# q and k in two float32r parts in the partitions' halves: a score matmul of 34 rows and a maxima matmul of 32 rows

### Which function is being tuned?

```python
def attention(x, Wq, Wk, bk, Wv, Wo, bo):      # b=4, s=1024, 16 heads of 8
    q = split_heads(x @ Wq.T)
    k = split_heads(x @ Wk.T + bk)
    v = split_heads(x @ Wv.T)
    scores = einsum('bhqd,bhkd->bhqk', q, k) * (1 / sqrt(8))
    attn = softmax(scores, axis=-1)
    return merge_heads(einsum('bhqk,bhkd->bhqd', attn, v)) @ Wo.T + bo

h = layernorm(x) * (1 + ca) + sa
x = x + ga * attention(h, ...)
h = layernorm(x) * (1 + cb) + sb
x = x + gb * fp4_linear(silu(fp4_linear(h, w_gate)) * fp4_linear(h, w_up), w_down)
```

### What does the change do?

q and k are held in two parts of type float32r (4 bytes) instead of three of bf16. The four products of parts make 32 rows. Heads 0 and 1 of a step lie in partitions 0 to 63, heads 2 and 3 in partitions 64 to 127; in each half rows 0 to 31 hold the products and rows 32 and 33 the shift. So a score matmul contracts 34 rows and a maxima matmul 32. For r = 0 and 1 the scores are of the lower half and the maxima of the upper one, for r = 2 and 3 the other way round. The middle part, its copies on VectorE and ScalarE and its subtraction on GpSimd go; q is written to HBM once instead of three times; a step is loaded by 13 DMAs instead of 5, and the shift rows by 4 instead of 2. Two scratch tiles of the rounding (xq2, hq2) are dropped, the result written in place.

```diff
-PARTS = 3
+PARTS = 2
 ROWS = PARTS * PARTS * HD
-SHIFT = 96
+MROWS = ROWS
+SHIFT = MROWS
 SROWS = SHIFT + 2
+HALF = 64
 MLEAD = 11
 PLEAD = 12
 SLOTS = 4
 FIRST_WRITES = ((0, 4), (4, 2), (6, 2), (8, 4))
-WRITES = 16 * 5
+WRITES = 16 * 3
+LOADS = 16 * 13
...
-        qkr = sb("qkr", [P, SLOTS, 2, P])
-        parts = sb("parts", [P, 2, PARTS, PLEAD, P], BF16)
+        parts = sb("parts", [P, 2, PARTS, PLEAD, P], F32R)
...
-        kop = sb("kop", [P, NG, NR, S], BF16)
-        qop = sb("qop", [P, NG, NR, CH], BF16)
+        kop = sb("kop", [P, NG, NR // 2, S], F32R)
+        qop = sb("qop", [P, NG, NR // 2, CH], F32R)
...
+        def mx_of(hg, r):
+
+            return (2 if r < 2 else 0) + hg // QT, hg % QT
...
-                k, q = (parts[:, m, :, slots].rearrange("p s n t -> p s (n t)") for m in (1, 0))
+                k, q = (parts[:, m, :, slots].bitcast(F32).rearrange("p s n t -> p s (n t)") for m in (1, 0))
                 sp.dma_start(kparts_d[:, :, cols].rearrange("s p t -> p s t"), k).then_inc(written, 16)
-                for m in range(PARTS):
-                    sp.dma_start(qparts_d[:, m, :, cols].rearrange("s p t -> p s t"), q).then_inc(written, 16)
+                sp.dma_start(qparts_d[:, :, cols].rearrange("s p t -> p s t"), q).then_inc(written, 16)
...
-                rows = kparts_d.rearrange("s (d h) t -> (s d) h t", h=NH)[:, NR * g:NR * g + NR, :]
-                for n in range(PARTS):
-                    sp.dma_start(kop[24 * n:24 * n + 24, slot], rows[:, :, bass.ds(batch_col, S)]).then_inc(s_kq[slot], 16)
-                rows = qparts_d.rearrange("s n (d h) t -> (s n d) h t", h=NH)[:, NR * g:NR * g + NR, :]
-                sp.dma_start(qop[0:ROWS, slot], rows[:, :, bass.ds(chunk_col, CH)]).then_inc(s_kq[slot], 16)
+                for half in range(2):
+                    heads = slice(NR * g + 2 * half, NR * g + 2 * half + 2)
+                    k_rows = kparts_d.rearrange("s (d h) t -> s d h t", h=NH)[:, :, heads, bass.ds(batch_col, S)]
+                    q_rows = qparts_d.rearrange("s (d h) t -> (s d) h t", h=NH)[:, heads, bass.ds(chunk_col, CH)]
+                    for n in range(PARTS):
+                        at = half * HALF + n * PARTS * HD
+                        for again in range(PARTS):
+                            sp.dma_start(kop[at + again * HD:at + (again + 1) * HD, slot].bitcast(F32), k_rows[n]).then_inc(s_kq[slot], 16)
+                        sp.dma_start(qop[at:at + PARTS * HD, slot].bitcast(F32), q_rows).then_inc(s_kq[slot], 16)
...
-                    sp.dma_start(qop[SHIFT + n:SHIFT + n + 1, slot].rearrange("p r (q t) -> p (r q) t", t=P), shift[:, n, :])\
-                        .then_inc(s_sh[slot], 16)
+                    for half in range(2):
+                        at, rows = half * HALF + SHIFT + n, slice(half * NR * QT // 2, (half + 1) * NR * QT // 2)
+                        sp.dma_start(qop[at:at + 1, slot].bitcast(F32).rearrange("p r (q t) -> p (r q) t", t=P), shift[rows, n, :].bitcast(F32))\
+                            .then_inc(s_sh[slot], 16)
...
-                head, q, half = u // 8, u // 2 % QT, u % 2
+                (head, q), half = mx_of(hg, r), r % 2
+                base = head // 2 * HALF
 
                 if positive(32 * j + (u - 2 if u >= 3 else (-1, 0, -2)[u])):
                     pe.wait_ge(s_mxr, value(32 * j + (u - 2 if u >= 3 else (-1, 0, -2)[u])))
-                nc.tensor.matmul(mx_ps[u % 3][:, :], qop[0:SHIFT, slot, head, q * P:(q + 1) * P],
-                                 kop[0:SHIFT, slot, head, half * 512:(half + 1) * 512], start=True, stop=True).then_inc(s_mx, 1)
+                nc.tensor.matmul(mx_ps[u % 3][:, :], qop[base:base + MROWS, slot, head % 2, q * P:(q + 1) * P],
+                                 kop[base:base + MROWS, slot, head % 2, half * 512:(half + 1) * 512], start=True, stop=True).then_inc(s_mx, 1)
...
+                base = r // 2 * HALF
                 if kt == 0 and r == 0:
 
-                    pe.wait_ge(s_sh[g], value(32 * (c + 1)))
+                    pe.wait_ge(s_sh[g], value(64 * (c + 1)))
                 if positive(n - 1):
                     pe.wait_ge(s_exp, value(n - 1))
-                nc.tensor.matmul(st_ps[n % 2 if isinstance(n, int) else r % 2][:, :], kop[0:SROWS, g, r, kt * P:(kt + 1) * P],
-                                 qop[0:SROWS, g, r, :], start=True, stop=True).then_inc(s_st, 1)
+                nc.tensor.matmul(st_ps[n % 2 if isinstance(n, int) else r % 2][:, :], kop[base:base + SROWS, g, r % 2, kt * P:(kt + 1) * P],
+                                 qop[base:base + SROWS, g, r % 2, :], start=True, stop=True).then_inc(s_st, 1)
...
-            def p_mid(t, par):
-                act.wait_ge(s_pr, value(t + 1))
-                put(parts[:, :, 1, own(t, par)], qkr[:, par]).then_inc(s_pmid, 1)
...
-                if kt == 0 and has_p(kind) and not (kind == 0 and g == 0):
-                    p_mid(i + PLEAD - 1, (g + 3) % 4)
...
-                nc.gpsimd.memset(kop[:, slot].bitcast(U32), ONES).then_inc(s_const, 1)
+                nc.gpsimd.memset(kop[:, slot].bitcast(F32), 1.0).then_inc(s_const, 1)
...
-            def p_rest(t, par):
+            def p_lo(t, par):
 
                 pool.wait_ge(s_phi, value(t + 1))
-                tt(qkr[:, par], qk[:, par], parts[:, :, 0, own(t, par)], ALU.subtract).then_inc(s_pr, 1)
-
-            def p_lo(t, par):
-                pool.wait_ge(s_pmid, value(t + 1))
-                tt(parts[:, :, 2, own(t, par)], qkr[:, par], parts[:, :, 1, own(t, par)], ALU.subtract).then_inc(s_plo, 1)
+                tt(parts[:, :, 1, own(t, par)], qk[:, par], parts[:, :, 0, own(t, par)].bitcast(F32), ALU.subtract).then_inc(s_plo, 1)
...
-            v.memset(kop[64:P, 0].bitcast(U32), ONES).then_inc(s_const, 1)
-            v.memset(kop[64:P, 1].bitcast(U32), ONES).then_inc(s_const, 1)
+            for slot in range(2):
+                v.memset(kop[:, slot].bitcast(F32), 1.0).then_inc(s_const, 1)
...
+                head, q = mx_of(hg, r)
+                v.tensor_reduce(mpart[:, par, head * QT + q, r % 2:r % 2 + 1], mx_ps[u % 3][:, :], AX_X, ALU.max).then_inc(s_mxr, 1)
...
-            def p_mid(t, slot):
-                dve.wait_ge(s_pr, t + 1)
-                v.tensor_copy(parts[:, :, 1, t], qkr[:, slot]).then_inc(s_pmid, 1)
...
-                    v.memset(qop[64:P, t].bitcast(U32), 0).then_inc(s_const, 1)
+                    v.memset(qop[:, t].bitcast(U32), 0).then_inc(s_const, 1)
```

More of the change, by code:

```diff
@@ L6 @@
 F32 = mybir.dt.float32
-BF16 = mybir.dt.bfloat16
+F32R = mybir.dt.float32r
 U32 = mybir.dt.uint32
@@ L41 @@
 MAGIC = 1.5 * 2**22
-ONES = 0x3F803F80
 EXPONENT, MAGNITUDE, SIGN = 0x7F800000, 0x7FFFFFFF, 0x80000000
@@ L130, in adaln_block @@
     ot_d = out_d.rearrange("b (n p) d -> (b n) p d", p=P)
-    kparts_d = nc.dram_tensor("kparts", [PARTS, P, T], BF16, kind="Internal").ap()
-    qparts_d = nc.dram_tensor("qparts", [PARTS, PARTS, P, T], BF16, kind="Internal").ap()
+    kparts_d = nc.dram_tensor("kparts", [PARTS, P, T], F32, kind="Internal").ap()
+    qparts_d = nc.dram_tensor("qparts", [PARTS, P, T], F32, kind="Internal").ap()
     vones_d = nc.dram_tensor("vones", [T, NH * VW], F32, kind="Internal").ap()
@@ L195, in adaln_block @@
         mneg = sb("mneg", [NR * QT, P])
-        shift = sb("shift", [NR * QT, 2, P], BF16)
+        shift = sb("shift", [NR * QT, 2, P], F32R)
         osb = sb("osb", [P, CH])
@@ L219, in adaln_block @@
         xq1 = sb("xq1", [P, P])
-        xq2 = sb("xq2", [P, P])
         aex = sb("aex", [P, P])
@@ L236, in adaln_block @@
         hq1 = sb("hq1", [P, FF])
-        hq2 = sb("hq2", [P, FF])
         hex_ = sb("hex", [P, FF])
@@ L270, in adaln_block @@
         s_pT, s_pxm, s_pqkv, s_pqk = sem("p_turned"), sem("p_mod"), sem("p_qkv"), sem("p_qkv_out")
-        s_phi, s_pr, s_pmid, s_plo = sem("p_hi"), sem("p_rest"), sem("p_mid"), sem("p_lo")
+        s_phi, s_plo = sem("p_hi"), sem("p_lo")
         s_pwr = [sem(f"p_written{n}") for n in range(SLOTS // 2)]
@@ L348, in x_rounded @@
             eng.wait_ge(s_xq1, value(n))
-            tt(xq2[:, :], xq1[:, :], amg[:, :], ALU.subtract).then_inc(s_xq2, 1)
+            tt(xq1[:, :], xq1[:, :], amg[:, :], ALU.subtract).then_inc(s_xq2, 1)
             eng.wait_ge(s_xq2, value(n))
@@ L352, in x_rounded @@
                 eng.wait_ge(s_T2, value(n - 1))
-            tt(xq[:, :].rearrange("p (b k) -> p b k", k=16), xq2[:, :].rearrange("p (b k) -> p b k", k=16),
+            tt(xq[:, :].rearrange("p (b k) -> p b k", k=16), xq1[:, :].rearrange("p (b k) -> p b k", k=16),
                asc[:, parity, :].unsqueeze(2).to_broadcast([P, 8, 16]), ALU.mult).then_inc(s_xq, 1)
@@ L374, in h_rounded @@
             eng.wait_ge(s_hq1, value(n))
-            tt(hq2[:, :], hq1[:, :], hmg[:, :], ALU.subtract).then_inc(s_hq2, 1)
+            tt(hq1[:, :], hq1[:, :], hmg[:, :], ALU.subtract).then_inc(s_hq2, 1)
             eng.wait_ge(s_hq2, value(n))
@@ L378, in h_rounded @@
```

(37 more changed lines are left out.)

### What did one profiled run look like?

The page is one execution under the profiler, slowest core; times in us unless marked ns, Lnnn a source line. Parts: engine busy times, 40 slices in busy tenths (PEclk is TensorE's granted clock), DMA queues, the critical chain, the costliest instruction groups (busy, mean ns, idle before and its releaser), DMA issues.

```text
span 1007.2 us, 20124 instructions
## 1 busy us (share of the span) xinstructions
PE 927.1 (92%) x5050; PEld 339.0 (34%) x5050; DVE 845.5 (84%) x1938; ACT 700.6 (70%) x1566; POOL 366.9 (36%) x629
## 2 busy tenths in 40 slices
PE   5399999999999998999979999999999999999854
PEld 3212222333333333333323333333333333333332
DVE  7899998889888887888868888788989899894375
ACT  4206777777887886777758777677777777778622
POOL 5500000124444443344434444333433344444442
PEclk9759999999999999899979999999999999999856
DMA  2822232323232322123232220322222222200000
GB/s 81 217 89 45 45 82 45 85 48 85 50 88 49 88 51 51 44 46 86 50 85 50 62 68 10 85 48 49 48 47 44 47 47 48 48 7 6 11 14 9
DMA packets 97860, 56.80 MB, mean 56 GB/s; under 512 B 39844, under 2 KB 88424, under 8 KB 97768
## 3 DMA queue, kind: packets, MB, share of 16 engines
q1 hardware_dynamic: 97768, 55.81, 23.8%
HBM read 38.49 MB, written 17.04 MB: 55 GB/s over the span
## 4 chain that ended last, share of the span: by engine, by line
PE 74%; DVE 10%; ACT 7%; issue 5%; DMA 1%; POOL 1%; SPq 1%; ACTq 1%; DVEq 0%; POOLq 0%
PE st L596 23%; PE o_ps L609 22%; PE mx L552 18%; ACT prob L826 5%; DVE mpart L1087 4%; PE a_ps L509 2%; PE b_ps L666 2%; PE b_ps L700 2%; PE b_ps L724 1%; PE b_ps L509 1%; PE a_ps L684 1%; DMA vop<-vones 1%; ACT sg L752 0%; SPq L417 0%; PE mx L532 0%
## 5 line engine op out<-in xcount | busy, mean ns | idle before, releaser
L1087 DVE TENSOR_REDUCE mpart<-mx 128x1 f32<-128x512 f32 x1024 | 668.3, 679 | 102.8 <-PE mx L552 90.4
L826 ACT ACTIVATE prob<-st 128x512 f32<-128x512 f32 x1024 | 556.0, 596 | 187.0 <-PE st L596 177.9
L552 PE MATMUL mx<-kop,qop 96*128 96x512 bf16 x1024 | 402.1, 394 | 22.0 <-DMA vop<-vones 13.1
L596 PE MATMUL st<-qop,kop 98*128 98x512 bf16 x1024 | 395.7, 388 | 13.8 <-ACT prob L826 6.5
L609 PE MATMUL o_ps<-prob,vop 128*9 128x512 f32 x2048 | 271.1, 602 | 0.2 <-ACT osb L752 0.2
L596 PEld LDWEIGHTS st<-qop,kop 98*128 98x128 bf16 x1024 | 98.9, 97 | 374.2 <-ACT prob L826 311.4
L552 PEld LDWEIGHTS mx<-kop,qop 96*128 96x128 bf16 x1024 | 100.9, 99 | 93.9 <-DVE mpart L1087 38.8
L609 PEld LDWEIGHTS o_ps<-prob,vop 128*9 128x9 f32 x2048 | 30.7, 88 | 101.7 <-issue 86.2
L976 POOL TENSOR_TENSOR yg<-y,gate_tab 128x128 f32<-128x128 f32 x32 | 14.8, 463 | 132.4 <-ACT y L752 132.2
L996 POOL TENSOR_TENSOR ars<-ave,negpow 128x1 f32<-128x1 f32 x32 | 18.2, 569 | 94.3 <-DVE ave L1269 94.3
L925 POOL TENSOR_TENSOR prs<-pve,negpow 128x1 f32<-128x1 f32 x32 | 18.1, 566 | 78.1 <-DVE pve L1075 78.1
(11 more groups left out here) (169 smaller groups left out, 968.0 us busy)
## 6 DMA issues: line engine op xcount, KB each, us to landing
kop<-kparts SPq DMA_DIRECT2D x96, 192.0 KB
qop<-qparts SPq DMA_DIRECT2D x32, 288.0 KB
qparts<-parts SPq DMA_DIRECT2D x36, 192.0 KB, 2.7
vop<-vones SPq DMA_DIRECT2D x32, 144.0 KB
qparts<-parts SPq DMA_DIRECT2D x6, 384.0 KB, 4.8
kparts<-parts SPq DMA_DIRECT2D x12, 192.0 KB, 2.7
xres<-in_L_attn_x SPq DMA_DIRECT2D x32, 64.0 KB, 1.8
out<-res SPq DMA_DIRECT2D x32, 64.0 KB, 1.6
```

Source lines behind the costliest of these rows:

```text
L552: nc.tensor.matmul(mx_ps[u % 3][:, :], qop[0:SHIFT, slot, head, q * P:(q + 1) * P], kop[0:SHIFT, slot, head, half * 512:(half + 1) * 512], ...
L596: nc.tensor.matmul(st_ps[n % 2 if isinstance(n, int) else r % 2][:, :], kop[0:SROWS, g, r, kt * P:(kt + 1) * P], qop[0:SROWS, g, r, :], st ...
L826: nc.scalar.activation(prob[:, kt % 2, r, :], st_ps[r % 2][:, :], ACT.Exp, scale=SCALE)\
L1087: v.tensor_reduce(mpart[:, par, u // 2, u % 2:u % 2 + 1], mx_ps[u % 3][:, :], AX_X, ALU.max).then_inc(s_mxr, 1)
```

### How fast was the old version?

| what | us |
|---|---|
| median of 2 runs (range) | 1008.9 (1007.6 to 1010.2) |
| profiled execution, its span | 1007.2 |
| TensorE busy | 927.1 (92%) |
| VectorE busy | 845.5 (84%) |
| ScalarE busy | 700.6 (70%) |
| GpSimd busy | 366.9 (36%) |

### Did it help?

| | before | after |
|---|---|---|
| median of 2 runs (range), us | 1008.9 (1007.6 to 1010.2) | 2295.2 (2294.7 to 2295.8) |
| profiled execution, its span, us | 1007.2 | 2294.7, span 2292.8 |
| TensorE busy, us | 927.1 (92%) | 2230.0 (97%) |
| VectorE busy, us | 845.5 (84%) | 913.8 (40%) |
| ScalarE busy, us | 700.6 (70%) | 765.4 (33%) |

The account below looks back on a forecast made before the run. TensorE bounds the loop before, with VectorE close behind; paired matmuls make VectorE the bound. At 95% busy instead of 87%, the loop's 870 us become 797, 73 less, giving 936 us, range 895 to 1005.

Parts of the forecast that it names:

- The failed step: Loop of 256 rounds: score and maxima matmuls in opposite row halves run in pairs, 0.88 us a round instead of 1.76.
- The clock rival: Whole kernel: a less busy TensorE brings a lower granted clock, perhaps 1060 us; no own chance, slower in all 0.11.
- The float32r rival: Loop matmuls: float32r needs more than one pass, 0.87 us each, some 1400 us; no own chance, slower in all 0.11.
- the prediction's pairs: Score and maxima matmuls, paired at 0.88 us a round, if a float32r column costs what a bf16 column does.
- VectorE as the new bound: Loop: VectorE, needing 2.95 us a round, busy 95% instead of 87%, takes 870 us to 797, 73 less.
- the new loads, the copies and the removed middle part: Outside the bounding path: DMA share 0.26 leaves room for more loads; the removed part takes a little off ScalarE and GpSimd.
- VectorE's maximum: Row maximum in the loop: still takes 679 ns after the change, four a round being 2.7 us.

### Why was the prediction wrong?

The prediction said 936 us (895 to 1005), faster with a chance of 0.78 and slower with one of 0.11; the kernel took 2295. The 936 came from score and maxima matmuls running in pairs, which would have left VectorE as the bound.

**The main cause: two tile sizes in turn.** The score matmul contracts 34 rows of a half, the maxima matmul 32. They alternate, and the array puts every load and every matmul in series: one matmul each 0.72 us at half clock, where the kernel before had one each 0.22 us at full clock and 0.43 at half. With the maxima matmul widened by two rows of zeros to 34, and the shift rows moved up so that the score matmul contracts 36, the kernel took 1122 us instead of 2295. With both at 32 rows (the shift left out) it took 1171, with 64 and 62 rows 1006. So 32 rows and 34 rows lie on two sides of a step. We read it as a tile of 32 rows and one of 64; the runs show the step, and that 34 and 36 rows pair, but no run put 34 rows beside 64. The Trainium skill, TensorEngine Tiling (Array Packing), Key Properties, says that a change of tiling mode drains TensorE; this case's trace agrees: 0.44 us of idle loader after each load with unequal tiles, pairs starting a median 4 ns apart with equal ones.

The changed kernel shows the other side too. Before its first score matmul the maxima matmuls run alone:

```profile
49.75 0.28 PEld L561 LDWEIGHTS mx<-kop,qop 32*128 32x128 f32 x1 [0.32 <-DVE mpart L1084]
50.35 0.28 PEld L561 LDWEIGHTS mx<-kop,qop 32*128 32x128 f32 x1 [0.31 <-DVE mpart L1084]
```

One follows another after 0.60 us, held only by VectorE's maximum, at the same half clock and with the same load of 0.28 us. That is less than the 0.72 us of load and matmul in series, so here the load overlaps. And the kernel before has a gap of this kind, where maxima matmuls of 128 output rows give way to weighted ones of nine:

```profile
501.49 0.12 PEld L609 LDWEIGHTS o_ps<-prob,vop 128*9 128x9 f32 x8 [0.43 <-issue]
```

The load row stood idle for 0.43 us there and waited for nothing that the profile shows, while between score and maxima matmuls of 98 and 96 rows the loads were hidden. It was a sign to be read beforehand; that it has the same cause was not tested.

**The failed step** was "the score matmul and the maxima matmul that follows it lie in opposite halves of the rows, so I expect them to run in pairs". The overlap it drew on, four weighted matmuls in 0.98 us, was one of four tiles of the same shape. The diff had 34 rows beside 32, and the forecast took both for half an array and gave the change from one to the other no cost. It cost 0.72 us a matmul where 0.22 us a pair was expected.

**The parts of the loss.** The runs give two of them, both at half clock. float32r's longer load, exposed because nothing overlaps: 377 us (2295 against 1918 us with bf16 in the same tiles). The bf16 load in series: 0.536 us a matmul against the 0.43 us of the kernel before where its own clock was at half (a matmul at 77.12, 77.55, 77.97 us of its timeline), so about 0.11 x 2048 = 220 us. The rest of the 1286 us is about 690. We put it to the clock, which stood at 0.5 in one stretch of 2198 us. An estimate from rows comes near: 2048 matmuls at 0.43 instead of 0.22 us make 430 us, and 256 groups of weighted matmuls at 1.82 instead of 0.98 us make 215. No run had unequal tiles at the full clock, so this share is not measured.

**The clock rival**, a lower granted clock, was there, at "perhaps 1060 us", reasoned from a less busy TensorE. The clock did fall, and for far longer, but with TensorE busy for 97% of the span. Nor do the kernels with equal tiles bear the reason out: from 160 to 400 us the one with 36 and 34 rows was busy for 229.6 us at a clock of 0.89, the one with 64 and 62 rows for 227.2 us at 1.00. Why the alternating tiles keep it at half is not isolated: it did so in float32r (0.511 over the span) and in bf16 (0.513), and in no run with equal tiles.

**The float32r rival** (more than one pass, 1400 us) was wrong in its mechanism: the 0.44 us behind a load is the same in float32r and in bf16, so a float32r column costs what a bf16 column costs, as the prediction's pairs assumed. What float32r costs is the load: 189 ns against 97 over 98 rows, 285 against 100 in the unequal tiles at half clock. With float32r over 98 and 96 rows, each product then the sum of two heads' scores, the kernel took 1056 us, against 1009 before.

**VectorE as the new bound,** busy for 95% of the loop instead of 87%, was to save 73 us. That did not come even with pairs. With 64 and 62 rows, clock 0.94, the kernel took 1006 us, against 1009 before it on the same chip. From 160 to 400 us, windows view of that kernel:

```profile
160.00:400.00 240.00, 227.17 (x1390) 89.83 (x1382) 212.52 (x490) 189.36 (x419) 84.85 (x146) 1.00 0.29 55
```

VectorE is busy for 212.5 of 240 us, 89% and not the 95% assumed. A pair took 0.33 us in float32r and not 0.22, so less array time was freed, and the loads of the score matmul waited 287 us for exponentials from 160 to 900 us, against 254 before. By these rows a part of the freed time turned into waiting for the exponential that frees one of two score banks; that this wait is what holds the kernel at 1006 us was not tested. In bf16, with the shorter load and 36 and 34 rows, the kernel took 992 us (one run, clock 0.881).

**What held:** the new loads, the copies and the removed middle part are no bound (DMA share 0.13 after, 0.29 with 64 and 62 rows), and VectorE's maximum kept its 0.69 us.

### What carries over to other kernels?

Before counting on two matmuls in different rows of the array to overlap, compare the rows that they contract: 34 beside 32 ran in series here, 36 beside 34 in pairs, as if 32 rows filled one tile and 34 needed the next larger one. Bring both to the same size, if need be with rows of zeros; here two such rows were worth 1173 us. Look in the timeline for the load row: a load that starts only when the matmul before it has streamed, here after 0.44 us of idle, is the sign that the two don't overlap. And treat the granted clock as part of every such forecast: at half clock 512 columns took 0.43 us instead of 0.22, and a float32r load 0.28 us instead of 0.19.

### What did the runs show of the hardware?

- Equal tiles in opposite halves start a median 4 ns apart; a pair of float32r matmuls of 512 columns is followed by the next after 0.33 us, of bf16 ones after 0.22 us, where nothing else holds it. Matmuls of 34 and of 32 rows in turn run with load and matmul in series, one each 0.72 us in float32r and 0.54 us in bf16, at a clock of 0.5.
- The Trainium skill, TensorE: Matmul & The Clock Gate, Part 3, The mechanism, says that a weight load overlaps a running matmul only where its group of rows differs. The kernel before does not follow this: loads and matmuls share rows 0 to 95, and matmuls start every 0.22 us with loads of 0.10 us hidden. That agrees with another sentence of the same section of the Trainium skill, by which a load that targets "the background weight buffer" is pulled ahead too. In the changed kernel the rows differ and the load of 0.28 us is exposed, so a different group of rows is not enough.
- The granted clock over the span at equal tiles and the same instructions: 0.760 with 32 and 32 rows contracted, 0.808 with 36 and 34, 0.941 with 64 and 62, the added rows being zeros times ones. The first and the last are single runs, the first without the shift, the last on another chip than the other two, where the kernel before took the same 1009 us; in bf16 with 36 and 34 rows it was 0.881 (one run). At 0.81 against 0.94 the time was 1122 against 1006 us.
